# Up stage with the quantised gate in place and 1024-column peaks; product peaks written out with one accumulator column per unit

**Trace summary.** One profiled execution on the slowest core, in us unless ns is written; L12 is line 12 of the kernel. 1 busy time (PEld: TensorE's weight loads), 2 busy tenths in 40 slices (PEclk: granted clock), 3 DMA queues, 4 the chain that ended last, 5 costly groups with the idle time before them and its releaser, 6 DMA issues.

```text
span 1245.9 us, 16556 instructions
## 1 busy us (share of the span) xinstructions
PE 1035.7 (83%) x5052; PEld 513.9 (41%) x5052; DVE 991.2 (80%) x1524; ACT 578.8 (46%) x930; POOL 52.5 (4%) x42
## 2 busy tenths in 40 slices
PE   3248999999848999999999988899700199999998
PEld 3025666666523444444444433344300044444443
DVE  6978888898787888888679999999989975555550
ACT  5534455554221222222268888666599822222220
POOL 0310000000000000000011221000000000000000
PEclk9658999999988999999999999999955599999999
DMA  9630222221344666665787887224299534444441
GB/s 317 221 106 18 85 85 84 72 75 57 83 121 122 185 187 184 188 186 187 228 245 249 267 265 252 119 101 154 108 273 311 203 140 171 169 171 169 170 171 49
DMA packets 136805, 204.00 MB, mean 164 GB/s; under 512 B 78016, under 2 KB 90432, under 8 KB 134720
## 3 DMA queue, kind: packets, MB, share of 16 engines
q1 hardware_dynamic: 136768, 203.56, 49.8%
HBM read 109.15 MB, written 76.55 MB: 149 GB/s over the span
## 4 chain that ended last, share of the span: by engine, by line
issue 34%; DVE 30%; PE 26%; ACT 5%; DMA 2%; DVEq 1%; SPq 0%; POOL 0%; ACTq 0%; POOLq 0%
PE bank L1213 17%; DVE arena L719 5%; DVE arena L696 4%; DVE arena L511 3%; PE bank L1227 3%; ACT arena L907 3%; DVE arena L715 2%; DVE arena L622 2%; PE bank L1142 2%; DVE arena L687 2%; PE bank L1111 1%; DMA arena<-gate_scratch 1%; DVE arena L486 1%; DVE arena L518 1%; DVE arena L482 1%
## 5 line engine op out<-in xcount | busy, mean ns | idle before, releaser
L1185 PE MATMUL bank<-arena 128*128 x2304 | 504.3, 381 | 29.7 <-DMA arena<-arena 17.7
L1185 PEld LDWEIGHTS bank<-arena 128*128 128x128 f16 x2304 | 224.8, 98 | 309.3 <-issue 24.3
L1213 PE MATMUL bank<-arena 128*128 128x512 f16 x1008 | 217.7, 379 | 0.0
L979 ACT ACTIVATE arena<-bank 128x512 f32<-128x512 f32 x180 | 106.2, 590 | 196.9 <-PE bank L1185 196.8
L1213 PEld LDWEIGHTS bank<-arena 128*128 128x128 f16 x1008 | 98.6, 98 | 118.9
L1051 ACT ACTIVATE arena<-arena 128x1024 int16<-128x1024 f32 x42 | 48.2, 1148 | 162.6 <-DMA arena<-up_scratch 133.7
L774 DVE SCALAR_TENSOR_TENSOR arena<-arena 128x1024 int16<-128x1024 int16 x48 | 61.4, 1280 | 74.9 <-ACT arena L1051 74.5
L1227 PE MATMUL bank<-arena 128*128 128x512 f16 x144 | 32.6, 390 | 97.1 <-DVE arena L783 97.1
L614 DVE TENSOR_REDUCE arena<-arena 128x1024 f32 (+1 forms) x48 | 58.4, 1216 | 47.8 <-ACT arena L979 47.8
L1142 PE MATMUL bank<-arena 128*128 128x512 f16 x384 | 88.3, 379 | 8.9 <-DVE arena L500 8.8
L1111 PE MATMUL bank<-arena 128*128 128x512 f16 x384 | 91.6, 390 | 1.5 <-issue 1.5
(11 more groups left out here) (184 smaller groups left out, 1310.5 us busy)
## 6 DMA issues: line engine op xcount, KB each, us to landing
arena<-up_scratch SPq DMA_DIRECT2D x84, 512.0 KB, 5.0
gate_scratch<-arena SPq DMA_DIRECT2D x48, 512.0 KB, 2.8
arena<-gate_scratch SPq DMA_DIRECT2D x48, 512.0 KB, 4.1
up_scratch<-arena SPq DMA_DIRECT2D x48, 512.0 KB, 3.7
arena<-in_x SPq DMA_DIRECT2D x8, 1024.0 KB, 15.0
h_scratch<-arena SPq DMA_DIRECT2D x8, 1024.0 KB, 4.7
arena<-h_scratch SPq DMA_DIRECT2D x8, 1024.0 KB, 4.8
out<-arena SPq DMA_DIRECT2D x7, 1024.0 KB, 4.3
```

Of the source, the lines that this page charges most:

```text
L979: nc.scalar.activation(STG[:, k % 3, o % 2, :], banks[o % MM][:, :], ACT.Copy).then_inc(stg_ready, 1)
L1185: last = nc.tensor.matmul(banks[o % MM][:, :], W[:, o, a, k, :], XT[:, cx, x_part, k, :], start=i == 0, stop=i == 3 * KD - 1)
L1213: last = nc.tensor.matmul(banks[par * TPC + tt][:, :], part[:, par, o, tt * P:(tt + 1) * P], WD[:, o // KD, :, a, o % KD, :], start=i == 0 ...
```

**Timings so far.**

| What | us |
|---|---|
| median of 3 runs | 1247.9 |
| the profiled execution, its time / its span | 1248.09 / 1245.9 |
| granted clock, mean | 0.93 |
| busy TensorE / VectorE / ScalarE / GpSimd | 1035.7 / 991.2 / 578.8 / 52.5 |
| first half of the up stage: first and last start of L687 (48 units) | 639.8 and 782.9 |
| second half: a unit on VectorE (distance of two L719 in the chain) | 2.39 |
| end of the second half on VectorE; TensorE busy in 880 to 900 us | 903.5; 15.33 |
| twelve matmuls in 800 to 880 us (187 records in 40 us, 214 ns each) | 2.57 |
| product-peak stage: three units in the timeline (939.04 to 944.05 us) | 5.01 |
| DMA share in 920 to 940 us, and what it moved | 0.97, 325 GB/s |
| chain of waits, first half: longest waits for a gate load | 4.1 to 4.8 |

**Reference program.**

```python
def act_qdq(x):
    qmax = 2.0 ** 15 - 1.0
    scale = jnp.maximum(jnp.max(jnp.abs(x)) / qmax, 1e-12)
    return jnp.clip(jnp.round(x / scale), -qmax - 1.0, qmax) * scale

# B, S, H, I = 2, 2048, 512, 1536
x = act_qdq(x)
up = act_qdq(x @ lpbq_dequant(w_up).T)
gate = act_qdq(x @ lpbq_dequant(w_gate).T)
sig = fixed_qdq_u16(jax.nn.sigmoid(gate))      # clip(round(s * 65536), 0, 65535) / 65536
gate = act_qdq(gate * sig)
o = act_qdq(gate * up)
return o @ lpbq_dequant(w_down).T
```

**Change tried.** In the first half the quantised gate is written by ScalarE into `G` itself, where the sigmoid and the peak of the product read it; the copies on VectorE and GpSimd and the tile `GQ` go. The running maximum per chunk goes too: each of the 48 units has its own accumulator column. The loop is written out. The peak of the up products is taken over 1024 columns, in both halves. In the second half two units are converted, then the peak is taken, then both are multiplied. In the product-peak stage, written out as well, the absolute gate alternates: even units on VectorE, now as a negation and a maximum of two tensors, odd units on ScalarE; the unused product is written as bf16, and the next up loads wait for `ua_ready` in place of `p_peaked`.

```diff
-            def peak_of_up(c, o, late=False):
-                dve.wait_ge(stg_ready, at((c + CHUNKS) * OT + o))
-                product = LU[:, o // 2, bass.ts(o % 2, CHUNK)] if late else STG[:, o // 2 % 3, o % 2, :]
-                nc.vector.tensor_reduce(col(u_peak, c * OT + o), product, axis=AX.X, op=ALU.max,
+            def peak_of_up(c, k, late=False):
+                dve.wait_ge(stg_ready, at((c + CHUNKS) * OT + 2 * k + 1))
+                unit = LU[:, k, :] if late else STG[:, k % 3].rearrange("p a b -> p (a b)")
+                nc.vector.tensor_reduce(col(u_peak, c * UPC + k), unit, axis=AX.X, op=ALU.max,
                                         apply_absolute_value=True).then_inc(up_peaked, 1)
...
-                    if k == 0:
-                        dve.wait_ge(gg_folded, at(c - 1))
-                    dve.wait_ge(sq_ready, at(q))
-                    if k % 2:
-                        peak_of_up(c, k)
-                    else:
-                        nc.vector.tensor_copy(G[:, q, :], GQ[:, k % 4, :])
-                    nc.vector.tensor_tensor_reduce(SJ[:, k % 4, :], GQ[:, k % 4, :], SQ[:, k % 4, :], -1.0, 0.0,
-                                                   op0=ALU.mult, op1=ALU.max,
-                                                   accum_out=gg_acc[:, k:k + 1]).then_inc(gg_peaked, 1)
-                dve.wait_ge(gg_peaked, at(c * (2 * UPC) + 2 * UPC - 1))
-                nc.vector.tensor_tensor(gg_run, gg_run, gg_acc, ALU.max).then_inc(gg_folded, 1)
+            for q in range(UNITS):
+                sigmoid_int(q)
+                if q > 0:
+                    gated_peak(q - 1)
+                if q % 2:
+                    peak_of_up(q // (2 * UPC), q // 2 % UPC)
...
+            def negated_gate(n):
+                if n > 0:
+                    dve.wait_ge(ga2_ready, at(n // 2 - 1))
+                nc.vector.tensor_scalar(NG, gate_of(n), -1.0, None, ALU.mult).then_inc(ng_ready, 1)
+            def gate_magnitude(n):
+                dve.wait_ge(ng_ready, at(n // 2))
+                nc.vector.tensor_tensor(AB[:, n % 3, :], gate_of(n), NG, ALU.max).then_inc(ga2_ready, 1)
...
+            for n in range(UNITS):
+                if n > 1:
+                    dve.wait_ge(p_peaked, at(n - 2))
+                if n % 2 == 0:
+                    if n + 2 < UNITS:
+                        negated_gate(n + 2)
+                    dve.wait_ge(ga2_ready, at(n // 2))
+                else:
+                    if n + 1 < UNITS:
+                        gate_magnitude(n + 1)
+                    dve.wait_ge(ga_ready, at(n // 2))
+                dve.wait_ge(ua_ready, at(n))
+                nc.vector.tensor_tensor_reduce(PJ[:, n % 2, :], AB[:, n % 3, :], UA[:, n % 3, :], 1.0, 0.0,
+                                               op0=ALU.mult, op1=ALU.max,
+                                               accum_out=p_acc[:, n:n + 1]).then_inc(p_peaked, 1)
...
-                    nc.scalar.activation(GQ[:, k % 4, :], GB[:, k % 4, :], ACT.Copy, scale=c_g).then_inc(gi_ready, 1)
-                    take_mm(c + CHUNKS, k, up=True)
-                    act.wait_ge(gi_ready, at(q))
-                    nc.scalar.activation(GB[:, k % 4, :], GQ[:, k % 4, :], ACT.Sigmoid, scale=s_g).then_inc(sig_ready, 1)
+            for q in range(UNITS):
+                act.wait_ge(ld_gb[q % 4], (q // 4 + 1) * 16)
+                nc.scalar.activation(G[:, q, :], GB[:, q % 4, :], ACT.Copy, scale=c_g).then_inc(gi_ready, 1)
+                take_mm(q // (2 * UPC) + CHUNKS, q % (2 * UPC), up=True)
+                act.wait_ge(gi_ready, at(q))
+                nc.scalar.activation(GB[:, q % 4, :], G[:, q, :], ACT.Sigmoid, scale=s_g).then_inc(sig_ready, 1)
...
-                    pool.wait_ge(gi_ready, at(q))
-                    nc.gpsimd.tensor_copy(G[:, q, :], GQ[:, k % 4, :]).then_inc(g_kept, 1)
...
-                    sp.wait_ge(p_peaked, at(i * UPC + k))
+                    sp.wait_ge(ua_ready, at(i * UPC + k))
                     load_up((i + 1) * UPC + k, k)
```

More of the change, by code:

```diff
@@ L127, in flamingo_kernel @@
         g_peak, g_top = small([UNITS]), small([UNITS])
-        u_peak = small([2 * UNITS])
+        u_peak = small([UNITS])
         top_i, top_sq = small([1], I16), small([1], U16)
         top_sig, top_g = small([1]), small([1])
-        gg_acc, gg_run = small([2 * UPC]), small([2 * UPC])
-        p_acc, p_run = small([UPC]), small([UPC])
+        gg_acc = small([UNITS])
+        p_acc = small([UNITS])
         W_RAW = view(144 * KB, [OT, D], F32)
@@ L200, in flamingo_kernel @@
         SJ = view(196 * KB, [4, PAIR], BF16)
-        GQ = view(188 * KB, [4, PAIR], I16)
         LU = view(96 * KB, [UPC, PAIR], F32)
@@ L206, in flamingo_kernel @@
         AB = view(120 * KB, [3, PAIR], I16)
+        PJ = view(126 * KB, [2, PAIR], BF16)
+        NG = view(130 * KB, [PAIR], I16)
         OH = view(96 * KB, [2, OT, CHUNK], F16)
@@ L270, in flamingo_kernel @@
             "mm_ready", "stg_ready", "stg_peaked", "up_peaked"))
-        gi_ready, sig_ready, sq_ready, g_kept, gg_peaked, gg_folded = (event(n) for n in (
-            "gi_ready", "sig_ready", "sq_ready", "g_kept", "gg_peaked", "gg_folded"))
+        gi_ready, sig_ready, sq_ready, gg_peaked = (event(n) for n in (
+            "gi_ready", "sig_ready", "sq_ready", "gg_peaked"))
         sig2_ready, sq2_ready, gg_ready = (event(n) for n in ("sig2_ready", "sq2_ready", "gg_ready"))
-        ua_ready, ga_ready, ga2_ready, p_peaked = (event(n) for n in (
-            "ua_ready", "ga_ready", "ga2_ready", "p_peaked"))
+        ua_ready, ga_ready, ng_ready, ga2_ready, p_peaked = (event(n) for n in (
+            "ua_ready", "ga_ready", "ng_ready", "ga2_ready", "p_peaked"))
         ui_ready, oi_ready, oh_ready, ol_ready, down_ready, y_ready = (event(n) for n in (
@@ L631, in _ @@
             step(nc.vector.tensor_scalar(d_u, w_undo[:, 1:2], s_x, None, ALU.mult))
-            step(nc.vector.memset(gg_run, 0.0))
-            step(nc.vector.memset(p_acc, 0.0))
-            step(nc.vector.memset(p_run, 0.0))
             def block_scales(c, m):
@@ L678, in _ @@
             step(nc.vector.tensor_tensor(top_g, top_i, top_sq, ALU.mult))
[L681 to L684, removed]
-                        peak_of_up(c, k)
-                    dve.wait_ge(sig_ready, at(q))
-                    nc.vector.tensor_scalar(SQ[:, k % 4, :], GB[:, k % 4, :], 65536.0, 65535.0, ALU.mult,
-                                            ALU.min).then_inc(sq_ready, 1)
-                    if k == 0:
-                        dve.wait_ge(gg_folded, at(c - 1))
-                    dve.wait_ge(sq_ready, at(q))
-                    if k % 2:
-                        peak_of_up(c, k)
-                    else:
-                        nc.vector.tensor_copy(G[:, q, :], GQ[:, k % 4, :])
-                    nc.vector.tensor_tensor_reduce(SJ[:, k % 4, :], GQ[:, k % 4, :], SQ[:, k % 4, :], -1.0, 0.0,
-                                                   op0=ALU.mult, op1=ALU.max,
-                                                   accum_out=gg_acc[:, k:k + 1]).then_inc(gg_peaked, 1)
-                dve.wait_ge(gg_peaked, at(c * (2 * UPC) + 2 * UPC - 1))
-                nc.vector.tensor_tensor(gg_run, gg_run, gg_acc, ALU.max).then_inc(gg_folded, 1)
@@ L701, in _ @@
-            dve.wait_ge(gg_folded, at(CHUNKS // 2 - 1))
-            step(nc.vector.tensor_reduce(gg_row, gg_run, axis=AX.X, op=ALU.max))
-            step(nc.vector.tensor_tensor(gg_row, gg_row, top_g, ALU.max), "gg_row")
[L704 to L716, removed]
-                    peak_of_up(c + CHUNKS // 2, k, late)
-                    dve.wait_ge(sq2_ready, at(q))
-                    nc.vector.scalar_tensor_tensor(G[:, q, :], SQ[:, k % 4, :], c_gg, G[:, q, :], ALU.mult,
-                                                   ALU.mult).then_inc(gg_ready, 1)
@@ L722, in _, with sigmoid_int, gated_peak @@
-            with dve.Fori(0, CHUNKS // 2 - 1) as c:
+            def sigmoid_int(q):
+                dve.wait_ge(sig_ready, at(q))
+                if q >= 4:
+                    dve.wait_ge(gg_peaked, at(q - 4))
+                nc.vector.tensor_scalar(SQ[:, q % 4, :], GB[:, q % 4, :], 65536.0, 65535.0, ALU.mult,
+                                        ALU.min).then_inc(sq_ready, 1)
+            def gated_peak(q):
+                dve.wait_ge(sq_ready, at(q))
+                nc.vector.tensor_tensor_reduce(SJ[:, q % 4, :], G[:, q, :], SQ[:, q % 4, :], -1.0, 0.0,
+                                               op0=ALU.mult, op1=ALU.max,
+                                               accum_out=gg_acc[:, q:q + 1]).then_inc(gg_peaked, 1)
@@ new lines, in _, with product_scale @@
+            for q in range(UNITS):
[4 more added lines that the diff above has]
+                    peak_of_up(q // (2 * UPC), q // 2 % UPC)
+            gated_peak(UNITS - 1)
+            dve.wait_ge(gg_peaked, at(UNITS - 1))
```

(89 more changed lines are left out.)

**Predicted.** The up stage was taken as bound by TensorE at 2.57 us a product once VectorE fell below it, the product-peak stage by VectorE at 1.62 us a unit. 1247.9 - 14 - 2 = 1232 us, range 1225 to 1241.

**Effect.** The kernel now needs 1.7% less time.

The changed kernel took 1226.19 us (median of 4 runs, 1225.75 to 1228.64) against 1248.13 us for the kernel before beside it (4 runs, 1245.51 to 1248.44): a ratio of 0.9833, 95% interval 0.9814 to 0.9852, 21.9 us less. What a whole kernel gains is given as the difference of medians; the ratios and their intervals are worked out from all runs and can lie 0.1% beside the quotient of the medians. The profiled execution has a span of 1224.8 us against 1245.9.

What follows compares the result with a forecast made beforehand.

Steps and rivals of the forecast that it cites:

- TensorE's idle time comes back: Up stage, first half: TensorE idles about 12 us between 680 and 800 us behind VectorE, which the change can give back.
- What makes VectorE slow: Up stage, first half: copies, GpSimd copying beside VectorE and two narrow peaks make 3.04 us a unit; without them about 2.4.
- GpSimd's disturbance: Up stage, first half: GpSimd's copies stretch VectorE's product peak to 1.34 us; without them it should fall to 1.22.
- The gate loads would slow the first half to 2.7 us a unit: Up stage, first half: gate loads asked for at about 300 GB/s against 262 make a unit 2.7 us, not 2.57.
- At most 14 us come back from the up stage: Up stage: TensorE's 12 us idle and VectorE's 8 us trail, less a last take and peak, cap the gain at 14 us.
- The product-peak stage: Product-peak stage: from ScalarE's 1.67 us a unit to VectorE's 1.62 over 48 units, 2 us gained.
- the feared slow maximum: Product-peak stage: the 16-bit maximum as slow as the old instruction, 1.88 us a unit, costing 10 us; part of the slower case.
- The slower side: Both stages: slow 16-bit maximum, and gate loads holding the first half at its old pace, 1257 us; chance of slower 0.03.

**Why the direction and the mechanism were right and the size was short.**

The forecast was 1232 us in a range of 1225 to 1241; it took 1226.2. The gain is 21.9 us where 16 were forecast.

**The main cause.** In the first half of the up stage VectorE took 3.04 us for a gate unit and TensorE 2.56 us for the product beside it. So TensorE filled its banks and stood still for 12 us, and VectorE, late at the start of the second half and hardly ever waiting in it, ended the stage. The change takes VectorE under TensorE in the first half. The gate written in place, with the loops of VectorE and ScalarE written out and nothing else of the change, took 1229.65 us, 18.2 of the 21.9 us. Three things go with it, each measured: GpSimd's copies, which stretched VectorE's instructions (without them alone 1239.2 us, 8.7 less); gaps of 0.2 us on VectorE behind each conversion, which a loop written out doesn't have (that alone 1240.4 us, 7.1 less, though the copies also happened to stretch VectorE 3.2 us less in its profile); and VectorE's own copies (without them and with the loop written out 1233.0 us, 14.9 less, so 7.8 for them).

Added up they are 23.6 us. VectorE's first half gives nearly all of that, and then TensorE sets a floor. One profile of each kernel, in us; `c_u` is the scale of the up products, which ends the stage:

| Kernel | VectorE's second half begins | from there to `c_u` | `c_u` made | last up matmul starts |
|---|---|---|---|---|
| before | 788.0 | 116.2 | 904.2 | 895.0 |
| without GpSimd's copies | 777.6 | 116.2 | 893.8 | 884.7 |
| VectorE's loop written out | 778.5 | 116.2 | 894.7 | 884.0 |
| loop written out, without VectorE's copies | 773.2 | 116.2 | 889.4 | 878.7 |
| gate in place, loops written out | 764.9 | 119.5 | 884.4 | 878.5 |
| the changed kernel | 764.7 | 121.6 | 886.3 | 878.7 |

In the first four VectorE goes through the second half in the same 116.2 us, so what its first half saves reaches the end of the stage in full, even where TensorE's last matmul is already as early as it gets (889.4 us against 884.4). With the gate in place the second half begins 23.1 us sooner and `c_u` comes 19.8 sooner: VectorE now idles there, and ScalarE, which feeds it, waits for TensorE's products, 28.9 us in all. The rest of the change in the up stage (peaks of 1024 columns, another order, one accumulator column per unit) brings `c_u` no sooner, 886.3 us against 884.4.

**TensorE's idle time comes back: right.** All 12 us are gone from the windows, and in the changed kernel the chain that ended last is TensorE's matmuls without a break from 632.79 to 879.07 us.

**What makes VectorE slow: two of its three terms right, one worth nothing on the whole, one not seen.** The forecast named VectorE's copies, GpSimd's disturbance, and two peaks of 512 columns against one of 1024. The last, taken alone, gave 1249.6 us, a ratio of 1.0011 (0.9993 to 1.0028): in its profile the first half was 4.2 us shorter and the second, in the old order, 3.6 us longer. Not seen were the gaps that the written-out loop takes away. The forecast of 2.4 us a unit for VectorE was near (it is busy in 18.36 of 20 us at 2.56 us a unit), but what it named does not lead there from 3.04: the copies are 0.21 us a unit, GpSimd's stretch of the product 0.12 and of the conversion 0.08, the wide peak 0.07, which leaves 2.56. The missing 0.18 are the gaps, 8.7 us over 48 units.

**The gate loads would slow the first half to 2.7 us a unit: wrong.** It takes 2.56 us. The loads and stores moved 305 to 309 GB/s, the rate as forecast, at a DMA share of 0.91 to 0.92, but ScalarE waited for no gate load. It cost the forecast nothing, as TensorE's pace, not this term, went into the sum.

**At most 14 us come back from the up stage: the term that was too small; it is 17.9.** The forecast took TensorE's 12 us of idle time and the 8 us by which VectorE trailed it, less a last take and peak: 12 from TensorE and 2 from the trail. The trail, from the last matmul's start to `c_u`, gave 1.6 us, 9.2 before and 7.6 after. TensorE gave 16.3, over 4 more than its idle time. Its 2304 gate and up matmuls, before and after (busy us, mean ns, idle us, of which 17.7 outside the up stage):

```profile
L1185 PE MATMUL bank<-arena 128*128 x2304 | 504.3, 381 | 29.7 <-DMA arena<-arena 17.7
L1188 PE MATMUL bank<-arena 128*128 x2304 | 499.9, 380 | 17.7 <-DMA arena<-arena 17.7
```

The trace of the kernel before has the 4.4 us more of busy time. Matmuls in a stream start 0.216 us apart, while the record of one lasts 0.379 us, so at each stop some 0.16 us of standing still counts as busy: at sixteen places the next matmul came over 0.3 us behind the one before at full clock, 14.5 us above 0.216 in all, of which 12.0 count as idle. Another 1.4 us went at the lower clock, as these 2 us windows show (columns: window, sum, busy us of TensorE, its weight loads, VectorE, ScalarE, GpSimd, granted clock, DMA share, GB/s):

```profile
784.00:786.00 2.00, 0.48 (x3) 0.00 (x0) 1.93 (x5) 0.13 (x1) 0.00 (x0) 1.00 0.00 0
786.00:788.00 2.00, 0.45 (x2) 0.17 (x3) 1.07 (x7) 2.00 (x3) 0.37 (x1) 0.76 0.00 0
788.00:790.00 2.00, 2.00 (x6) 0.72 (x5) 1.96 (x3) 2.00 (x4) 0.00 (x0) 0.50 0.65 262
790.00:792.00 2.00, 2.00 (x10) 0.84 (x8) 2.00 (x4) 2.00 (x5) 0.00 (x0) 0.89 0.23 94
```

After 3.1 us of idle time at the change of halves the granted clock was 0.50, the lower level of 1.2 GHz. Seven matmuls from 787.55 to 790.09 us started 0.40 to 0.43 us apart in place of 0.216, and the window at 0.50 touches six of them, a window at 1.00 eleven.

**The product-peak stage: mechanism right, size 3.6 in place of 2 us.** The negation took 428 ns and the 16-bit maximum 693, as forecast, and the feared slow maximum didn't come. Products follow each other at 1.64 us (77.2 us for 47), forecast 1.62; before it was 1.70 over the whole stage (79.9 us), not the 1.67 read from three units in the timeline. That is 2.7 us, and the first product starts 1.8 us behind `c_u` in place of 2.6. With this stage alone the kernel took 1245.7 us, 2.2 us less than the kernel before beside it. In its profile ScalarE waited 4.8 us for one up load where it waited 3.2 in the changed kernel, which is the 1.6 us by which the stage was longer (80.6 us from `c_u` to the last product, against 79.0); why that load came later is open.

**The slower side did not come.** It had the 16-bit maximum as slow as the old one-instruction absolute value, 1.88 us a unit, and the gate loads holding the first half at its old pace; its terms add up to 1258 us, not to the 1257 that it gave. It was also misread: the 4.1 to 4.8 us in the chain are the loads themselves, whose median from issue to landing is 4.1 us, while ScalarE in the kernel before stood still for a gate load 1.6 us at the longest, 15.7 us in 20 waits.

**What to carry to other kernels.**

When an engine is a little slower per step than the one it feeds, look at everything that makes a step long: its own instructions, those that another engine's copies stretch (a mean above the median, with a long maximum, shows them), and the gaps between an instruction and the one that waits for it. Count the gain up to the next engine's floor and no further: three savings of 7 to 9 us each gave 18 together, and the same copies on GpSimd that had cost 8.7 us cost nothing when added to the changed kernel (1226.1 us), where VectorE with them took 2.64 us a unit, so little over TensorE's 2.56 that six banks and a faster second half made it up. Look also past the stretch that is slow: here VectorE hardly waited in the next one, so it carried its delay to the end. And reckon a stall of TensorE from start to start of its matmuls: 12 us of idle time came with 4 us more, 1.4 of them by the clock.

**What the runs showed of the hardware.**

**VectorE and GpSimd hold each other up.** With a GpSimd copy from 723.02 to 724.06 us, a two-input product that began at 723.46 took 1.68 us, and its longest took 2.09, where the median is 1.22; the conversion (one f32 tensor to 16 bits) went up to 1.52 from 0.69. The f32 peak never changed: 672 to 687 ns over 96 instructions in the same kernel. VectorE's own copy, 0.43 us, took up to 1.14 in the kernel whose only change is the written-out loop. GpSimd's copies took 1.34 us on average and up to 2.09, where their median is 1.04. Without the copies on GpSimd the product's mean was 1216 ns. By the Trainium skill, "SBUF — State Buffer", "Who interferes with whom", VectorE and GpSimd share a port pair that the one who comes first holds for its whole instruction, which a two-input instruction, a copy and a tensor-scalar operation may need and a reduction doesn't; the traces agree for all four (the product, the copy and the conversion stretched, the reduction at 687 ns at most).

**In a loop a wait right behind its instruction cost VectorE 0.2 us more than the same wait written out.** In the kernel whose only change is the written-out loop, the peak follows the conversion at 0.72 us (739.72 to 740.44), and in the kernel before at 0.92 (722.86 less 721.94). Loop and constants came together; which of the two does it (the wait against a register's value, or the address from one) was not separated.

**ScalarE is at its limit too.** In the changed kernel's first half its three activations of a unit start 1.04, 0.48 and 1.04 us apart, 2.56 in sum, as long as TensorE's twelve matmuls, and it is busy in 20.00 of 20 us. The chain names TensorE; whether ScalarE would hold a quicker TensorE back there was not tried.

**Spread.** The kernel before ran from 1243.5 to 1252.7 us over 19 runs, the changed one from 1225.75 to 1228.64 over four: GpSimd's copies and VectorE may meet at other places in each run and change the pace of the first half. That this is the reason was not shown.
